# Expert up products with the turned rows held and the weights moving, and the GELU output turned for the down product

### Which function is being tuned?

```
logits = h2 @ gate_w + gate_b                        # h2: (2048, 192)
wts, sel = jax.lax.top_k(logits, 2)
wts = softmax(wts)
cw = (one_hot(sel, 8) * wts[..., None]).sum(axis=1)
for e in range(8):
    he = gelu(h2 @ w1[e] + b1[e], approximate=False)  # (2048, 768)
    res = res + cw[:, e:e+1] * (he @ w2[e] + b2[e])    # (2048, 192)
return x + res
```

### Which lines change?

`m_up` now holds a tile's turned rows (five terms) and moves the expert's weights, 512 and then 256 columns at a time: ten products of these widths in place of 30 of 128. The hidden values come out with rows on partitions, so ScalarE applies GELU once, to fp32, and TensorE turns that result in six fp32 transposes (`m_turn_hidden`). ScalarE then copies the turned values to bf16 (`m_hi`), and VectorE subtracts from PSUM. The hidden values and their turned copies have one buffer each; the down products come one step later (tile i-1 beside the up products of tile i+1).

```diff
+        M_HALVES = (slice(0, 4 * P), slice(4 * P, HIDDEN))
+        def m_hidden(half):
+            return ps[0][:, half, 0:(4 - 2 * half) * P]
+        def m_x_out(i):
+            return ps[0][:, 2 + i % 2, 0:ROW // 2].bitcast(BF16)
+        def m_turned_hidden(half):
+            return ps[1][:, half, 0:(4 - 2 * half) * P]
...
             def m_up(i, expert):
                 pe.wait_ge(sem("m_x"), i + 1)
-                if i >= 2:
-                    pe.wait_ge(sem("m_gelu"), 2 * (i - 1))
                 x = e_x[i % 2]
                 sides = (x[:, 0:P], x[:, P:2 * P], x[:, 2 * P:3 * P], x[:, 0:P], e_xe[i % 2])
-                for m in range(HT):
+                for half, cols in enumerate(M_HALVES):
+                    if i >= 1:
+                        pe.wait_ge(sem("m_gelu"), 2 * (i - 1) + half + 1)
                     for k, side in enumerate(sides):
-                        at = k * HIDDEN + m * P
-                        last = nc.tensor.matmul(ps[0][:, 2 * (i % 2) + m // 4, m % 4 * P:(m % 4 + 1) * P],
-                                                e_at(expert, at, P), side, start=(k == 0), stop=(k == CHUNKS - 1))
-                    if m in (3, 5):
-                        last.then_inc(sem("m_up"), 1)
+                        last = nc.tensor.matmul(m_hidden(half), side,
+                                                e_at(expert, k * HIDDEN + cols.start, cols.stop - cols.start),
+                                                start=(k == 0), stop=(k == CHUNKS - 1))
+                    last.then_inc(sem("m_up"), 1)
+
+            def m_turn_hidden(i):
+                for half, cols in enumerate(M_HALVES):
+                    pe.wait_ge(sem("m_gelu"), 2 * i + half + 1)
+                    if i >= 1:
+                        pe.wait_ge(sem("m_lo"), 2 * (i - 1) + half + 1)
+                    for at in range(cols.start, cols.stop, P):
+                        last = nc.tensor.transpose(m_turned_hidden(half)[:, at - cols.start:at - cols.start + P],
+                                                   e_he[i % 2][:, at:at + P], ident[:, :])
+                    last.then_inc(sem("m_hturned"), 1)
...
-            for i in range(-1, TILES):
+            for i in range(-1, TILES + 1):
...
                 if i + 1 < TILES:
-                    m_up(i + 1, expert)
-                if 0 <= i:
-                    m_down(i, older)
+                    m_up(i + 1, experts[i + 1])
+                if 0 <= i < TILES:
+                    m_turn_hidden(i)
+                if 1 <= i:
+                    m_down(i - 1, experts.pop(i - 1))
...
             def m_gelu(i):
                 if i >= 2:
+                    act.wait_ge(*after("m_hturned", 2 * (i - 1)))
+                for half, cols in enumerate(M_HALVES):
+                    act.wait_ge(sem("m_up"), 2 * i + half + 1)
+                    nc.scalar.activation(e_he[i % 2][:, cols], m_hidden(half), ACT.Gelu).then_inc(sem("m_gelu"), 1)
+
+            def m_hi(i):
+                if i >= 2:
                     act.wait_ge(sem("m_down"), i - 1)
-                    hidden = ps[0][:, 2 * (i % 2) + half, 0:cols.stop - cols.start]
-                    nc.scalar.activation(e_hi[i % 2][:, cols], hidden, ACT.Gelu)
-                    nc.scalar.activation(e_he[i % 2][:, cols], hidden, ACT.Gelu).then_inc(sem("m_gelu"), 1)
...
+                    nc.scalar.activation(e_hi[i % 2][:, cols], m_turned_hidden(half), ACT.Copy).then_inc(sem("m_hi"), 1)
+            for i in range(-1, TILES):
+                if i + 1 < TILES:
+                    m_gelu(i + 1)
+                if 0 <= i:
+                    m_hi(i)
...
-                    dve.wait_ge(sem("m_gelu"), 2 * i + half + 1)
-                    nc.vector.tensor_tensor(e_lo[i % 2][:, cols], e_he[i % 2][:, cols], e_hi[i % 2][:, cols],
+                    dve.wait_ge(*after("m_hi", 2 * i + half + 1))
+                    nc.vector.tensor_tensor(e_lo[i % 2][:, cols], m_turned_hidden(half), e_hi[i % 2][:, cols],
                                             ALU.subtract).then_inc(sem("m_lo"), 1)
...
-            for i in range(-1, TILES):
-                if 0 <= i and i + 2 < TILES:
+            for i in range(TILES + 1):
+                if i + 2 < TILES:
                     m_x(i + 2)
-                if 0 < i:
+                if 1 <= i:
                     m_y(i - 1)
-                if i + 1 < TILES:
-                    m_lo(i + 1)
-            m_y(TILES - 1)
+                if i < TILES:
+                    m_lo(i)
```

More of the change, by code:

```diff
@@ L64 @@
     "a_zero": "tok0_pturned",
+    "m_hi": "gate_xn",
+    "m_hturned": "gate_xturned",
     "t_exp": "tok0_pT_a",
@@ L1108, in m_turn @@
                     pe.wait_ge(sem("m_x"), i - 1)
-                o = ps[1][:, i % 2, 0:ROW // 2].bitcast(BF16)
                 for c in range(3):
-                    last = nc.tensor.transpose(o[:, c * P:(c + 1) * P], e_row[i % 4][:, c * P:(c + 1) * P], identb[:, :])
+                    last = nc.tensor.transpose(m_x_out(i)[:, c * P:(c + 1) * P], e_row[i % 4][:, c * P:(c + 1) * P],
+                                               identb[:, :])
                 last.then_inc(sem("m_turned"), 1)
@@ L1149, in _ @@
             m_turn(1)
-            expert = older = None
-            for i in range(-1, TILES):
-                older = expert
+            experts = {}
+            for i in range(-1, TILES + 1):
                 if i + 1 < TILES:
-                    expert = pe.value_load(tile_e[0:1, i + 1:i + 2], min_val=0, max_val=EXPERTS - 1)
+                    experts[i + 1] = pe.value_load(tile_e[0:1, i + 1:i + 2], min_val=0, max_val=EXPERTS - 1)
                 if 0 <= i and i + 2 < TILES:
@@ L1509, in m_gelu @@
                 if i >= 2:
+                    act.wait_ge(*after("m_hturned", 2 * (i - 1)))
[4 more added lines that the diff above has]
+                if i >= 2:
                     act.wait_ge(sem("m_down"), i - 1)
-                for half, cols in enumerate((slice(0, 4 * P), slice(4 * P, HIDDEN))):
-                    act.wait_ge(sem("m_up"), 2 * i + half + 1)
+                for half, cols in enumerate(M_HALVES):
+                    act.wait_ge(*after("m_hturned", 2 * i + half + 1))
                     if i >= 2:
                         act.wait_ge(sem("m_lo"), 2 * (i - 2) + half + 1)
-                    hidden = ps[0][:, 2 * (i % 2) + half, 0:cols.stop - cols.start]
-                    nc.scalar.activation(e_hi[i % 2][:, cols], hidden, ACT.Gelu)
-                    nc.scalar.activation(e_he[i % 2][:, cols], hidden, ACT.Gelu).then_inc(sem("m_gelu"), 1)
-            for i in range(TILES):
-                m_gelu(i)
+                    nc.scalar.activation(e_hi[i % 2][:, cols], m_turned_hidden(half), ACT.Copy).then_inc(sem("m_hi"), 1)
[4 more added lines that the diff above has]
+                    m_hi(i)
             def a_xT_out(k):
@@ L1913, in m_x @@
                     dve.wait_ge(sem("m_up"), 2 * (i - 1))
-                rows = ps[1][:, i % 2, 0:ROW // 2].bitcast(BF16)
+                rows = m_x_out(i)
                 nc.vector.tensor_copy(e_x[i % 2], rows)
```

### Where does the old version spend its time?

How to read it: one execution, slowest core, us unless ns; L and a number is a source line. 1 busy time by engine, 2 the same in 40 slices (tenths; PEclk the granted TensorE clock), 3 DMA queues, 4 the chain that set the end, 5 groups by cost and what they waited for, 6 DMA issues and landing times.

```text
span 1732.8 us, 44781 instructions
## 1 busy us (share of the span) xinstructions
PE 1339.4 (77%) x19314; PEld 1142.0 (66%) x19314; DVE 890.0 (51%) x2335; ACT 471.8 (27%) x878; POOL 238.8 (14%) x248
## 2 busy tenths in 40 slices
PE   6888877887779999999539999708488898975151
PEld 5768866886657677777527777607488888875131
DVE  4454445444545546342533333346257776663976
ACT  1222122212224324241323333204213333313140
POOL 3100000005022000000170000170532222200000
PEclk9668767876879969595559999958578897775566
DMA  8000000003021000000130111120000000000001
GB/s 299 1 18 18 18 0 18 18 10 90 0 67 59 2 2 2 1 2 2 49 116 30 40 40 38 38 64 1 2 4 4 4 4 4 4 3 1 1 0 36
DMA packets 28771, 48.07 MB, mean 28 GB/s; under 512 B 3632, under 2 KB 21696, under 8 KB 28352
## 3 DMA queue, kind: packets, MB, share of 16 engines
q1 hardware_dynamic: 25536, 39.33, 7.4%
q0 software_dynamic: 3072, 6.30, 1.2%
HBM read 33.20 MB, written 12.41 MB: 26 GB/s over the span
## 4 chain that ended last, share of the span: by engine, by line
PE 59%; DVE 22%; POOL 7%; ACT 6%; issue 5%; DMA 0%; SPq 0%; POOLq 0%; ACTq 0%; DVEq 0%
PE ps L1123 8%; PE ps L837 7%; PE ps L1235 6%; PE ps L947 4%; PE ps L903 4%; PE ps L1138 4%; DVE big L513 3%; DVE big L518 3%; POOL big L772 2%; PE ps L857 2%; PE ps L1009 2%; POOL big L776 2%; PE ps L972 2%; PE ps L531 2%; PE ps L1283 2%
## 5 line engine op out<-in xcount | busy, mean ns | idle before, releaser
L1235 PE MATMUL ps<-big 128*128 128x32 bf16 x7680 | 218.0, 181 | 51.6 <-DVE big L2000 26.0
L1235 PEld LDWEIGHTS ps<-big 128*128 128x128 bf16 x7680 | 207.8, 99 | 62.9 <-DVE big L2000 30.9
L1123 PE MATMUL ps<-big 128*128 128x128 bf16 x1170 | 141.5, 218 | 0.9 <-DVE big L1916 0.4
L531 PE MATMUL ps<-ident,big 128*128 128x128 f32 x384 | 82.6, 397 | 70.6 <-ACT big L525 70.6
L1123 PEld LDWEIGHTS ps<-big 128*128 x1170 | 111.6, 96 | 27.3 <-issue 2.3
L531 PEld LDWEIGHTS ps<-ident,big 128*128 128x128 f32 x384 | 70.7, 209 | 86.8 <-ACT big L525 86.8
L837 PE MATMUL ps<-consts,big 96*128 96x192 f32 x512 | 114.6, 391 | 12.1 <-POOL iota L701 12.1
L837 PEld LDWEIGHTS ps<-consts,big 96*128 96x128 f32 x512 | 110.8, 260 | 13.0 <-issue 12.1
L1923 DVE TENSOR_TENSOR big<-big 128x512 bf16<-128x512 f32 x78 | 41.7, 559 | 102.9 <-ACT big L1517 102.5
L1988 DVE TENSOR_REDUCE big<-ps 128x24 f32<-128x48 f32 x160 | 32.9, 206 | 118.2 <-PE ps L1235 117.4
L1744 DVE TENSOR_REDUCE big<-ps 128x12 bf16<-128x1536 f32 x32 | 56.2, 1758 | 54.4 <-PE ps L972 54.4
(11 more groups left out here) (360 smaller groups left out, 2500.0 us busy)
## 6 DMA issues: line engine op xcount, KB each, us to landing
big<-x_dram SPq DMA_DIRECT2D x16, 384.0 KB, 3.4
consts<-packed_dram SPq DMA_DIRECT2D x1, 4459.0 KB, 17.9
rows_dram<-big SPq DMA_DIRECT2D x1, 3744.0 KB, 18.1
big<-rows_dram SPq DMA_DIRECT2D x39, 96.0 KB, 2.0
results_dram<-big SPq DMA_DIRECT2D x39, 96.0 KB, 1.6
big<-w_dram SPq DMA_DIRECT2D x12, 288.0 KB, 3.9
big<-w_dram SPq DMA_DIRECT2D x16, 192.0 KB, 3.4
big<-w_dram SPq DMA_DIRECT2D x4, 576.0 KB, 5.8
```

The source lines that it names most:

```text
L531: last = nc.tensor.transpose(ps[s][:, k // 4, (k % 4) * P:(k % 4 + 1) * P], bufs[s].p[:, k * P:(k + 1) * P], ident[:, :])
L1123: last = nc.tensor.matmul(ps[0][:, 2 * (i % 2) + m // 4, m % 4 * P:(m % 4 + 1) * P], e_at(expert, at, P), side, start=(k == 0), stop=(k == ...
L1235: last = nc.tensor.matmul(sums_wide(g, k), kernel_part(i, part)[:, at:at + P], x, start=(part == 0), stop=(part == 1), skip_group_check=True)
```

### What were the times without the change?

| what | value |
|---|---|
| median of 3 runs | 1737.64 us (1720.54 to 1749.71) |
| profiled execution | 1734.57 us, span 1732.8 us |
| TensorE products busy | 1339.4 us, 77% of the span |
| expert stage, 910 to 1117 us | 207 us: TensorE 205.20 busy, weight loads 159.11, VectorE 77.72, ScalarE 68.00 |
| granted TensorE clock in the expert stage | 0.99 of full speed |
| L1123, up products | 1,170 products, 141.5 us busy, 8% of the chain that ended last |
| L1138, down products | 468 products, 63.4 us busy, 4% of that chain |

### Faster or slower?

Slower: a run takes 6.5% more time than it did.

The changed kernel takes 1834.24 us (median of 10 runs, 1826.16 to 1876.33), the kernel before in the same comparison 1720.11 us (1712.98 to 1749.71): a ratio of 1.065, 95% interval 1.061 to 1.069. It is 114 us slower, where 1695 us was forecast from the 1737.64 us of the first three runs of the kernel before.

What follows compares the result with a forecast made beforehand. TensorE, busy 205 of 207 us, was taken to bound the expert stage. A tile's period falling from 5.22 to about 4.05 us saves 46 us over 39 tiles: 1737.6 - 46 + 3, about 1695 us, range 1676 to 1716.

Steps and rivals of the forecast that it cites:

- Thirty up products of 3.58 us a tile become 1.63 us: Expert stage, TensorE: the same 3,840 columns pass behind ten weight loads at the down products' pace, 1.95 us less a tile.
- Six fp32 transposes cost 0.66 us: Expert stage, TensorE: added work per tile, at 0.109 us each, from twelve that took 1.31 us start to start.
- A step of 3.93 us: Expert stage, one tile's new period on TensorE: 0.17 + 1.63 + 0.66 + 1.47 us, against 5.22 us before.
- loss at the switches: TensorE, between operand types: some loss that brings the tile's period from 3.93 to about 4.05 us.
- the ends of the pipeline: Expert stage: the longer pipeline gives back about 3 us of the 46 us saved.
- VectorE's sum and subtraction fit narrowly: Expert stage, VectorE: 0.54 us and 0.69 us, about 1.5 us with handoffs, against 1.8 us of TensorE's turning and up products.
- The rival: Expert stage: single buffers for hidden values and turned copies make TensorE wait; period 5.5 us, kernel 1,751 us.
- Nothing else binds there: Expert stage: only TensorE limits it, busy 205 of 207 us at a granted clock of 0.99.

### Why was the prediction wrong?

**The main cause: each tile's rows came to TensorE 3.0 us late.** The row load of tile i+4 stood in SyncE's queue behind the store of tile i's result. The change does tile i's down product, and with it sum and store, one tile later, while the turning of rows stays where it was. So the load lost its lead of one tile: the idle time of TensorE ahead of the row turning grew from 28.2 to 132.1 us, nearly all of the 28.2 lying ahead of the first tile. With the load moved ahead of the store, and nothing else, the changed kernel took 1674.7 us against 1834.2. With the load held back by one tile in the kernel before, that kernel took 1866.8 us in its one run against 1715.7, with the same wait of 3.0 us.

**The second part: with the idle time the clock fell.** The mean granted clock of the expert stage fell from 0.99 to 0.78 (0.75 through its middle): most tiles ran in part or whole at the lower of the clock's two levels, 1.2 in place of 2.4 GHz, and ten up products took as long as 3.2 us from start to start instead of 1.63. With the wait filled with 24 useless products per tile the clock stayed at 0.99 and the kernel took 1795.4 us, 39 us less. The Trainium skill ("TensorE: Matmul & The Clock Gate", HAM oscillation — how this bites in real kernels) describes a kernel that waits for a DMA before each block of work and starts every block at the slow clock. The trace agrees in the main, at 3.0 us of idle time a tile and a clock of 0.75 through the middle of the stage, but not for every tile: those at 912.42 and 919.55 us began at full speed behind the same wait.

The three kernels with the new products give the sum, by the length of the expert stage in one profiled execution each: 209.0 us before; 162.3 with the row loads in time, so the change itself saves 46.7; about 274 with the wait but a full clock, so the wait costs some 112; 333.8 as it was made, so the slow clock costs some 60 more. The medians of whole runs put the wait at 121 us (1674.7 to 1795.4) and the slow clock at 39 (1795.4 to 1834.2). The two accounts differ because the profiled executions began the stage at different times, 902.6, 913.2 and 889.8 us, after code that is the same in all three. So the slow clock cost 39 us by one account and 60 us by the other, and the runs do not narrow it down.

Point by point:

- *Thirty up products of 3.58 us a tile become 1.63 us.* Right: 1.62 to 1.63 us at full clock. The columns are the same 3,840, so what became cheaper goes with the number of products and weight loads, 30 before and ten now; no run tells these two apart.
- *Six fp32 transposes cost 0.66 us, taken from another stage.* Right to the hundredth.
- *A step of 3.93 us, or 4.05 us with some loss at the switches, and 46 us saved, less 3 at the ends of the pipeline.* The sum was right as far as TensorE's work goes: with the rows in time the step was 3.92 us, and the stage became 46.7 us shorter with its ends included, where 43 was forecast. The loss at the switches did not appear; 39 steps of 3.92 in place of 5.22 us save 50.7 us, so the ends took about 4.
- *VectorE's sum and subtraction fit narrowly, and the single buffers are the strongest risk.* The first held. The rival named the wrong buffers: with the rows in time a step took 3.92 us, all of it TensorE's own work, so they did not bind.
- *"Nothing else binds there."* This is the step that failed. It was read from TensorE's busy share of the old stage, 205 of 207 us, and a busy engine does not show how late its data could still come. The wait for the rows was put at nothing, and the clock was left at full speed. The one ring that the change tightened, from down product to sum to store to row load to turning, was left out of the sum; it added 3.0 us to each of 35 tiles. The old trace had it in full: the sum began at 999.95, the load was issued at 1000.88 and took 2.0 us to land, so its rows were there at about 1002.9 and were turned at 1004.52. That is 1.6 us to spare, while a down product one tile later takes away a whole step. The wait could be worked out: a sum of 0.54 us, the store's issue of 0.32 us and 2.0 us to landing come to 2.9 us a tile, and 3.0 was measured.

The change as an idea was worth about what was forecast: with the row load moved ahead of the store it is 41 us faster than the kernel before (1674.7 against 1715.7, ratio 0.973, interval 0.967 to 0.979), where 43 us was forecast. As it was made it is 6.5% slower.

### What carries over to other kernels?

When a pipeline gets a step longer, list every buffer and every queue entry that follows the delayed step, and ask which of them the undelayed steps still need; a load that stands behind a store in one in-order queue inherits the store's delay. A busy engine hides how little lead its loads have, so take the lead from the trace (time of use less time of landing) and compare it with the step that the change adds. An idle time of a few microseconds in each round can also cost the clock: here 3.0 us of waiting a tile cost about 112 to 121 us by itself and 39 to 60 us more through the products that ran slower.

### What did the runs show of the hardware?

- A small load took 2.0 us from issue to landing (96 KB, 1.9 to 2.1 us in the changed kernel). The Trainium skill ("DMA: Bandwidth & Descriptors", Anatomy of one DMA) puts the fixed cost of a DMA at about 2.0 us, to which the bytes add; it measured this on GpSimd's path. The loads here, issued by SyncE, took 2.0 us with their bytes.
- The same idle time did not always bring the clock down. The tiles at 912.42 and 919.55 us, each behind 3.0 us of waiting, ran their up products at full speed (1.80 us); the tile at 1007.22 us, behind 3.02 us, took 3.41 us.
- Idle time is not the only thing that goes with the low clock. The two rows below show 600 to 640 us, a stretch of an earlier stage in code that the change does not touch, in the kernel before and in the changed one (length, busy time of TensorE, weight loads, VectorE, ScalarE and GpSimd, granted clock, DMA share, GB/s). The first ran at 0.53 with TensorE busy throughout, behind an idle time of only 0.69 us that ended at 599.5 us. The second ran at full clock, although the same idle time of 0.69 us ended at 603.3 us. What decides it is not shown by any run here.

```profile
600.00:640.00 40.00, 40.00 (x360) 29.36 (x360) 13.65 (x42) 10.96 (x24) 0.00 (x0) 0.53 0.00 1
600.00:640.00 40.00, 36.31 (x604) 28.61 (x603) 25.19 (x80) 17.52 (x39) 0.00 (x0) 1.00 0.01 2
```

- Useless work made a kernel faster: 24 products of 256 columns in each wait took 39 us off the median; the products behind them ran at full clock.
- fp32 transposes of 128x128 stepped at 0.109 us at full clock (12 in 1.31 us before the change, six in 0.66 us after it), though each one's duration is 0.27 us; the duration alone would have charged six of them 1.6 us a tile.
